# Another set-up and another order of the first pairs in a fused graph-network kernel

**Profiler page.** The page is one execution under the profiler, slowest core; times in us unless marked ns, Lnnn a source line. Parts: engine busy times, 40 slices in busy tenths (PEclk is TensorE's granted clock), DMA queues, the critical chain, the costliest instruction groups (busy, mean ns, idle before and its releaser), DMA issues.

```text
span 831.3 us, 20996 instructions
## 1 busy us (share of the span) xinstructions
PE 813.2 (98%) x6219; PEld 772.2 (93%) x6219; DVE 706.2 (85%) x2001; ACT 692.9 (83%) x1673; POOL 537.4 (65%) x591
## 2 busy tenths in 40 slices
PE   7899999999999999999999999999999999999996
PEld 6799999999999999999999999999999999999995
DVE  5898888898888888888888888888888888888772
ACT  4788888888888888888888888888888888888774
POOL 3376766766666666676676666766666666676653
PEclk9999999999999999999999999999999999999999
DMA  7244344344344334334334334344344344344201
GB/s 196 53 90 104 89 97 102 90 96 93 100 96 102 93 93 109 87 93 113 83 93 114 83 92 103 90 96 107 87 95 104 89 96 108 84 98 103 47 26 39
DMA packets 245064, 77.54 MB, mean 93 GB/s; under 512 B 202324, under 2 KB 237016, under 8 KB 244952
## 3 DMA queue, kind: packets, MB, share of 16 engines
q1 hardware_dynamic: 243864, 75.16, 37.8%
q10 hardware_dynamic: 1088, 1.05, 0.4%
HBM read 43.39 MB, written 32.77 MB: 92 GB/s over the span
## 4 chain that ended last, share of the span: by engine, by line
PE 92%; DVE 3%; issue 2%; ACT 1%; POOL 1%; DMA 1%; ACTq 0%; DVEq 0%; POOLq 0%
PE bank L991 42%; PE bank_p L991 36%; PE bank_turned L991 7%; PE bank_T L991 5%; PE bank_T L1010 2%; DMA w_raw<-in_L_gnn_Wk 1%; DVE stats L693 0%; POOL y__lo L392 0%; DVE hb L822 0%; POOL w_p_lo L422 0%; DVE alpha L766 0%; ACT y_full L616 0%; POOL rstd L383 0%; DVE y_lo L687 0%; ACT y_hi L571 0%
## 5 line engine op out<-in xcount | busy, mean ns | idle before, releaser
L392 POOL TENSOR_TENSOR y__lo<-y_full,y__hi 128x256 fp32r<-128x256 f32 x256 | 209.9, 840 | 177.0 <-ACT y_full L616 177.0
L991 PE MATMUL bank_p<-w_p_hi,h0T_hi 128*128 128x258 f32 (+1 forms) x512 | 175.7, 360 | 2.3 <-POOL w_p_lo L422 2.2
L991 PE MATMUL bank_p<-w_p_lo,h0T_hi 128*128 128x258 f32 (+1 forms) x512 | 165.2, 338 | 0.0
L383 POOL TENSOR_TENSOR rstd<-veps,minus_half 128x2 f32<-128x2 f32 x128 | 89.6, 700 | 98.4 <-DVE veps L710 98.2
L616 ACT ACTIVATE y__hi<-bank,bias_col 128x256 fp32r<-128x256 f32 x256 | 121.4, 474 | 30.9 <-PE bank L991 30.8
L991 PE MATMUL bank_p<-w_p_hi,h0T_lo 128*128 128x258 f32 (+1 forms) x512 | 142.6, 340 | 0.0
L991 PE MATMUL bank<-w_gcn_hi,y__hi 128*128 128x256 f32 x512 | 130.2, 290 | 2.2 <-ACT y__hi L616 1.3
L991 PE MATMUL bank<-w_gcn_lo,y__hi 128*128 128x256 f32 x512 | 123.6, 277 | 0.0
L616 ACT ACTIVATE y_full<-bank,bias_col 128x256 f32<-128x256 f32 x256 | 121.4, 474 | 0.0
L402 POOL TENSOR_TENSOR x1b<-x,bias_out 128x512 f32<-128x512 f32 x64 | 110.0, 1719 | 0.0
L991 PEld LDWEIGHTS bank_p<-w_p_hi,h0T_hi 128*128 128x128 f32 x512 | 96.5, 189 | 9.1 <-POOL w_p_lo L422 1.7
(11 more groups left out here) (100 smaller groups left out, 2216.1 us busy)
## 6 DMA issues: line engine op xcount, KB each, us to landing
x_in<-in_x SPq DMA_DIRECT2D x64, 256.0 KB, 2.9
x_new<-x_out SPq DMA_DIRECT2D x64, 256.0 KB, 2.2
h_rows<-h SPq DMA_DIRECT2D x61, 256.0 KB, 2.0
h_blocks<-h_rows SPq DMA_DIRECT2D x244, 64.0 KB, 2.5
adj_blocks<-in_adj SPq DMA_DIRECT2D x256, 32.0 KB, 2.0
w_raw<-in_L_gnn_Wk ACTq DMA_DIRECT2D x3, 256.0 KB, 6.9
w_raw<-in_L_gnn_W SPq DMA_DIRECT2D x3, 256.0 KB, 3.8
wv_raw<-in_L_gnn_Wv ACTq DMA_DIRECT2D x1, 256.0 KB, 3.9
```

The source lines that it names most:

```text
L383: pool.tensor_tensor(rstd[n][k % 2][:], veps[n][k % 2][:], minus_half[:], ALU.pow)\
L392: pool.tensor_tensor(y[n][1][:, c], y_full[n][:, c], plain(y[n][0][:, c]), ALU.subtract)\
L991: return pe.matmul(dst, stationary, moving, start=start, stop=stop, skip_group_check=True)
```

**Old kernel.**

- time, median of 3 runs: 832.94 us (832.87 to 833.06)
- span of the profiled execution: 831.3 us
- TensorE matmul busy: 813.2 us (98%)
- VectorE busy: 706.2 us (85%)
- ScalarE busy: 692.9 us (83%)
- GpSimd busy: 537.4 us (65%)
- chain that ended last, by engine: PE 92%, DVE 3%, issue 2%, ACT 1%, POOL 1%, DMA 1%
- granted TensorE clock, all 40 slices: 9 (90% or more)

**Task.**

```
h = relu(layernorm(x))
# layer 0: attention scores weight the adjacency, then three hops
Xw = h @ Wv + bv
sj, si = Xw @ aw[:d, 0], Xw @ aw[d:, 0]
e = leaky_relu(sj[:, None, :] + si[:, :, None] + ab[0], 0.2)
T = A * exp(e); T = T / (sum(T, -1) + 1e-12)
H = 0
for k in range(3): H += Xk @ Wk[k] + bk[k]; Xk = T @ Xk      # X0 = h
x = x + relu(H)
# layer 1: three graph convolutions
h = relu(layernorm(x))
x = x + gcn(relu(gcn(relu(gcn(h, W1, b1)), W2, b2)), W3, b3)  # gcn(h, W, b) = A @ (h @ W) + b
```

**Change tried.** The score row is loaded once and spread over the partitions by a TensorE product with ones; the score constant is summed by TensorE from the two vectors laid out in columns. The first pair's x comes in two loads from two queues, one of which stands ahead of the weights. The first norm subtracts the mean on VectorE and scales on ScalarE. VectorE makes the low part of the second of two projection weights. In the first round some work is put in another order. The diff without declarations:

```diff
-BUSY_FIRST, BUSY_BEFORE, BUSY_BETWEEN, BUSY_SCORES, BUSY_SUMS, BUSY_TAIL = 11, 14, 6, 4, 8, 8
+BUSY_FIRST, BUSY_BEFORE, BUSY_BETWEEN, BUSY_SCORES, BUSY_SUMS, BUSY_TAIL = 8, 6, 4, 2, 4, 8
 # sync
-            load_x(0)
-            sp.dma_start(aw_bc[:], aw.rearrange("(h d) o -> o h d", h=2).to_broadcast([P, 2, D]))\
-              .then_inc(score_weights_in, 16)
-            sp.dma_start(bv_bc[:], row(bv).to_broadcast([P, D])).then_inc(score_consts_in, 16)
+            sp.dma_start(x_in[0][:, 0, :], x[0]).then_inc(first_x_landed, 16)
+            sp.dma_start(aw_row[:], aw.rearrange("f o -> o f")).then_inc(score_row_in, 16)
             sp.dma_start(ab_bc[:], row(ab).to_broadcast([P, 1])).then_inc(score_consts_in, 16)
+            sp.dma_start(bv_cols[:], bv.rearrange("(c p) -> p c", p=P),
+                         allow_slow_non_contiguous=True).then_inc(score_consts_in, 16)
+            sp.dma_start(aw_cols[:], aw.rearrange("(h c p) o -> p h (c o)", h=2, p=P),
+                         allow_slow_non_contiguous=True).then_inc(score_consts_in, 16)
 # gpsimd
-            for n in range(2):
-                cols = slice(n * D, (n + 1) * D)
-                k_weights_low(2 + n, n, w_p01[0][:, :, cols], w_p01[1][:, :, cols], p01_weights_cut)
+            k_weights_low(2, 0, w_p01[0][:, :, 0:D], w_p01[1][:, :, 0:D], p01_weights_cut)
 # scalar
+            act.dma_start(x_in[0][:, 1, :], x[1]).then_inc(first_x_landed, 16)
             act.dma_start(wv_raw[:], Wv.rearrange("(c p) d -> p c d", p=P)).then_inc(score_weights_in, 16)
...
-            first_norm(0, 0)
+            def very_first_norm():
+                act.wait_ge(rstd_made[0], 1)
+                act.wait_ge(shift_made[0], 1)
+                for g in range(G):
+                    last = act.activation(h0[0][:, g, :], hb[0][:, g, :], ACT.Relu, scale=rstd[0][0][:, g:g + 1])
+                last.then_inc(norm_made[0], 1)
             act.wait_ge(p2_weights_in, 16)
             act.activation(w_p2[0][:, :, 0:D], w_raw[:, 2], ACT.Copy).then_inc(k_weights_hi, 1)
+            very_first_norm()
...
                     exponentials(a, k)
-                    if first(i):
-                        first_norm(1, 1)
...
                     aT_high(a, k)
+                if first(i):
+                    first_norm(1, 1)
...
                     hT_high(1, 1)
-                    gcn_weights_high((0,))
                     biases_copied()
...
                 if first(i):
+                    gcn_weights_high((0,))
                     first_norm(2, 2)
 # vector
-                dve.wait_ge(score_consts_in, 16 * 2)
-                for h in range(2):
-                    dot(bva[:, h:h + 1], bv_bc[:], aw_bc[:, h, :], 4 + h, bva_made)
...
+                dve.wait_ge(score_const_summed, 1)
+                dve.tensor_scalar(half_c[:], bank_2[:, 0:1], ab_bc[:], 0.5, ALU.add, ALU.mult)\
+                   .then_inc(half_c_made, 1)
+            def centre_first():
+                dve.wait_ge(mv_made[0], 1)
+                for g in range(G):
+                    last = dve.tensor_scalar(hb[0][:, g, :], x_in[0][:, g, :], mv[0][0][:, g, 0:1], None,
+                                             ALU.subtract)
+                last.then_inc(shift_made[0], 1)
+            def second_p01_weights_low():
+                dve.wait_ge(k_weights_hi, 3)
+                low(w_p01[1][:, :, D:2 * D], w_raw[:, 1], w_p01[0][:, :, D:2 * D], p01_weights_cut)
...
-            shift(0, 0, 0)
-            dve.wait_ge(score_weights_in, 16 * 2)
+            centre_first()
+            dve.wait_ge(score_weights_in, 16)
+            dve.wait_ge(score_row_spread, 1)
             for c in range(C):
                 for h in range(2):
-                    dot(wva[:, c, h:h + 1], wv_raw[:, c, :], aw_bc[:, h, :], 2 * c + h, wva_made)
+                    dot(wva[:, c, h:h + 1], wv_raw[:, c, :], bank_3[:, h * D:(h + 1) * D], 2 * c + h, wva_made)
...
                 hT_low(0, 0)
                 score_constant()
+                second_p01_weights_low()
                 x_statistics(1, 1)
                 moments(0, 1, 1, lambda: None)
                 guard_variance(0, 1, 1)
                 turn_adj(0, 0)
+                attention(0, 0)
                 shift(0, 1, 1)
                 p2_low(0, 0)
-                attention(0, 0)
                 aT_low(0, 0)
 # tensor
+            def spread_score_row():
+                pe.wait_ge(row_ones_made, 1)
+                pe.wait_ge(score_row_in, 16)
+                matmul(bank_3[:, 0:2 * D], ones[0:1, :], aw_row[:], True, True).then_inc(score_row_spread, 1)
+            def sum_score_constant():
+                pe.wait_ge(score_consts_in, 16 * 3)
+                for c in range(C):
+                    for h in range(2):
+                        last = matmul(bank_2[:, 0:1], bv_cols[:, c:c + 1].to_broadcast([P, P]), aw_cols[:, h, c:c + 1],
+                                      c == 0 and h == 0, c == C - 1 and h == 1)
+                last.then_inc(score_const_summed, 1)
             keep_busy(BUSY_FIRST)
+            spread_score_row()
             keep_busy(BUSY_BEFORE)
+            sum_score_constant()
...
-                if first(i):
-                    turn_h(1, 1)
                 if a is not None:
                     p01_product(a, k, 1, (1,))
                     ap_product(a, k)
                 if first(i):
+                    turn_h(1, 1)
+                    pe.wait_ge(wva_made, 2 * C)
                     pe.wait_ge(bias_rows_in, 16 * 2)
```

More of the change, by code:

```diff
@@ L95, in gnn_kernel @@
         wva = sb("wva", [P, C, 2])
-        aw_bc = sb("aw_bc", [P, 2, D])
-        bv_bc = sb("bv_bc", [P, D])
+        aw_row = sb("aw_row", [1, 2 * D])
+        aw_cols = sb("aw_cols", [P, 2, C])
+        bv_cols = sb("bv_cols", [P, C])
         ab_bc = sb("ab_bc", [P, 1])
@@ L101, in gnn_kernel @@
         ones = sb("ones", [K, P])
-        bva = sb("bva", [P, 2])
         half_c = sb("half_c", [P, 1])
-        c_sum = sb("c_sum", [P, 2])
         bias_h = sb("bias_h", [P, D])
@@ L170, in gnn_kernel @@
         score_weights_in = sem("score_weights_in")
-        score_consts_in = sem("score_consts_in")
+        score_row_in, score_row_spread = sem("score_row_in"), sem("score_row_spread")
+        score_consts_in, score_const_summed = sem("score_consts_in"), sem("score_const_summed")
         bias_rows_in = sem("bias_rows_in")
@@ L182, in gnn_kernel @@
         half_c_made = sem("half_c_made")
-        wva_made, bva_made, c_summed = sem("wva_made"), sem("bva_made"), sem("c_summed")
+        wva_made = sem("wva_made")
+        first_x_landed = sem("first_x_landed")
         k_weights_hi = sem("k_weights_hi")
@@ L713, in x_statistics @@
             def x_statistics(i, k):
-                dve.wait_ge(x_landed[i % X_SLOTS], 16 * (i // X_SLOTS + 1))
+                if first(i):
+                    dve.wait_ge(first_x_landed, 16 * G)
+                else:
+                    dve.wait_ge(x_landed[i % X_SLOTS], 16 * (i // X_SLOTS + (i % X_SLOTS > 0)))
                 statistics(0, i, k, x_in[i % X_SLOTS])
```

**Estimate beforehand.** After the start TensorE was taken to bound the kernel, so only the first round's handover could move the end: 1.3 + 0.3 - 0.85, some 0.75 us gained. Forecast 832.2 us, range 831.0 to 833.4 us.

**After the run.** New time over old: 1.0014, so close to no change.

| | before | after |
|---|---|---|
| time, median of 20 runs each | 833.44 us (832.87 to 835.28) | 834.86 us (833.84 to 835.91) |
| ratio to before | | 1.0014 (95% interval 1.0008 to 1.002) |
| span of the profiled execution | 831.3 us | 832.9 us |
| TensorE matmul busy | 813.2 us | 816.4 us |
| VectorE, ScalarE, GpSimd busy | 706.2, 692.9, 537.4 us | 706.2, 693.2, 537.8 us |

The change made the kernel slower, by 0.08 to 0.2%. The profile shows where: by the start of the steady rounds, which take 12.44 us each, it is 2.47 us behind.

The account below looks back on a forecast made before the run.

Parts of the forecast that it names:

- The shorter first norm brings the first product forward, which the weights hide.: First round: an earlier first product gains nothing, since the projection product waits for its weights anyway; no size given.
- The forecast gain of 1.3 us: Start of the projection product: about 1.3 us sooner, with its weights' low parts made on GpSimd and VectorE side by side.
- The late columns: Strongest way to a slower end: column loads delay the first turning, weights land 1.5 us later; about 833.7 us.
- The order of turning: Second pair's turning, copy and low part in series behind the attention product, about 1.95 us; order costs about 0.85 us.
- the closing of the turning's gap: First round: the product ends 0.3 us sooner because the second pair's turning no longer interrupts it.
- an estimate of 0 to 0.8 us sooner: Landing of the last projection weights, with the broadcast loads gone but half of x ahead in their queue.
- VectorE's low part: Set-up: VectorE's low part runs beside GpSimd's of about 1.26 us, which ends near 12.95 us.

Follow-up runs that it names:

- all five kernels with the change: The changed kernel (1.0014 of before) and, from it: sum moved 0.9989; 14 transposes 1.0001; both 0.9977; second pair's norm and turning put back 1.0027.

**Why the prediction was wrong.**

**The cause.** The changed kernel is slower because of two new things on TensorE in the first 16 us. The sum of the score constant stands ahead of the first pair's turning and waits for its late column loads, and the matmuls that follow run at half speed, since fewer transposes run ahead of them. With the sum moved off the path alone, the steady rounds (from 57.48 us on in the kernel before, 59.95 us in the changed one) began 2.71 us sooner than in the changed kernel, and the time fell from 1.0014 to 0.9989 of the kernel before. With 14 transposes of the identity instead of 6 alone they began 2.13 us sooner, at 1.0001. With both, 3.19 us sooner, and the kernel ran at 0.9977 of the kernel before (0.9967 to 0.9987), 831.72 us against 833.37 us. The two kernels with the sum moved leave the part bv times aw out of the constant that the scores take, so they price the wait and don't replace the changed kernel.

**Where the 2.47 us lie.** The product with the two projection weights starts 1.75 us later (14.26 to 16.01 us), from there to VectorE's guard of the attention's sum it takes 0.43 us longer, and from that guard to the steady rounds 0.29 us longer (38.45 us against 38.16 us). These last 0.25 to 0.29 us stand in all five kernels with the change; no run took them away, so their cause is open.

**The step that failed: "The shorter first norm brings the first product forward, which the weights hide."** The norm hardly came forward, from 7.94 us to 7.88 us at its end, as ScalarE now casts the third weights ahead of it. The product it feeds did not: it began at 12.52 us instead of 9.97 us. TensorE's stream is in order, and the sum stood ahead of the turning, so the turning inherited its wait: 1.74 us idle until the columns landed at 8.97 us, and 1.86 us for eight one-column products. From there the weights hid nothing. The last of them landed near 8.7 us, but ScalarE casts the last two behind the copy of the first turned pair, from 12.36 us on, so even the weights were late through this: they were all cut at 14.91 us, and TensorE came to them at 16.01 us. The forecast gain of 1.3 us from weights cut on two engines became a loss of 1.75 us at that product.

**The late columns** stood in the prediction as the strongest way to a slower end, with the weights landing 1.5 us later and a price of 833.7 us, but not in its sum. TensorE did wait for them ahead of the turning; the weights landed about 2.2 us sooner, not later (10.96 to 8.7 us). The rows before had the warning: the three loads that stood behind x in that queue took 5.3, 6.2 and 7.4 us to land, the last of them of 0.5 KB:

```profile
ab_bc<-in_L_gnn_ab SPq DMA_DIRECT2D x1, 0.5 KB, 7.4
```

The trace after has 785 more packets under 512 B up to 24 us, near the 768 elements of the two column loads. The Trainium skill, on the page DMA: Bandwidth & Descriptors, in Rules for kernel authors, says that a load whose last dimension is strided becomes one descriptor per element; the packet counts here agree. No run loads the columns in another way, so that they land late for this reason is not shown.

**The step that was missing: the clock.** Nothing in the prediction priced the fewer transposes. The kernel before:

```profile
1.65 4.87 PE L1169 MATMUL bank_p<-ident 128*128 128x128 f32 x25 [1.65 <-POOL ident L374]
...
10.16 0.28 PE L991 MATMUL bank_p<-w_p_lo,h0T_hi 128*128 128x258 f32 x1
...
10.28 0.28 PE L991 MATMUL bank_p<-w_p_hi,h0T_hi 128*128 128x258 f32 x1
```

And the kernel after:

```profile
1.66 1.97 PE L1189 MATMUL bank_p<-ident 128*128 128x128 f32 x8 [1.66 <-POOL ident L377]
...
3.76 2.04 PE L1011 MATMUL bank<-aw_row,ones 1*128 1x512 f32 x2
```

In the kernel before, TensorE ran 25 transposes in a row from 1.65 us on, and the matmuls of 258 columns that came later stood 0.12 us apart, though it too idled 1.48 us ahead of the first turning. After the change it ran 8, then 2.04 us of products with a single row, then 6, and then idled 1.74 us; the same matmuls stood 0.21 to 0.22 us apart from 12.90 us to 14.40 us, and the first product took 2.78 us on the chain. With 14 transposes instead of the 6, and nothing else changed, they stood 0.12 us apart and the product took 1.72 us. Here 258 columns in 0.215 us are 1.2 columns per ns, which fits the level of 1.2 GHz; in 0.12 us they are 2.15 per ns, close to that of 2.4 GHz. The profile's clock column reads 1.00 in both stretches, so the clock is read from these distances. The Trainium skill, TensorE: Matmul & The Clock Gate, Part 1, describes a gate that passes the full clock or half of it by how busy the engine has lately been; the two distances here agree.

**The order of turning.** The prediction held that the second pair's turning, copy and low part, now in series behind the product with the attention, would cost about 0.85 us, and that the closing of the turning's gap would give 0.3 us, so 0.55 us net. This counts the 0.3 us twice: its own figures, 1.95 us less 0.83 us less 0.3 us, give 0.82 us net, and with 1.3 us at the start a gain of 0.48 us, not 0.75 us. Measured, from the projection product to the guard of the sum the changed kernel takes 5.49 us (16.01 to 21.50) against 5.06 us before (14.26 to 19.32): 0.43 us. The series is there as described, but takes 1.72 us instead of 1.95 us, and the product with the attention ends 0.46 us sooner after its start instead of 0.3 us.

**The sum without the two losses.** With the sum moved and 14 transposes, the projection product starts 1.58 us sooner than before, and the steady rounds begin 0.72 us sooner; the prediction had 1.3 us and 0.75 us. The net agrees by luck. The start gained more, as the last weights had landed near 8.5 us instead of 10.96 us (an estimate of 0 to 0.8 us sooner stood there). What is given back was larger too, 0.86 us for 0.55 us: 0.60 us up to the guard and 0.26 us behind it, where the prediction had nothing.

**VectorE's low part** of the second projection weight was to run beside GpSimd's and not end after it. It took 1.37 us, where VectorE's low part of a turned pair took 0.69 us, and ended 0.55 us after GpSimd's. In the changed kernel TensorE came later still and this cost nothing; in the kernel with the sum moved and 14 transposes it set the start of the product (12.62 us, product at 12.68 us).

**From the rounds to the end.** The 2.47 us at the start of the steady rounds are 1.6 us in the two spans, 831.3 and 832.9 us. The profiled execution of the kernel before lost 0.87 us once on its way, when its rounds of 12.44 us slipped at 494 us (next section but one). In the profiled executions of the changed kernel and of the four others made from it no round slips: the last round starts 746.4 us after the first in each, 747.27 us in the kernel before. Whether their other executions lose the same is open. The measured ratio, 1.0014, is 1.2 us.

**What to carry to other kernels.**

In an in-order engine, work that is cheap and needed late still costs what its wait costs, if it is put ahead of work that is needed early: look up where each new wait stands in the stream, not only how long the work takes. Filler matmuls are part of the timing; when they are cut, price the following matmuls at the lower clock. And loads of few bytes in single elements can land as late as large ones (here 1 and 2 KB in 4.9 and 6.5 us, beside loads of 256 KB in 4.8 to 6.0 us): put them where nothing early waits for them.

**What the runs showed that was not expected.**

Some VectorE operations that read only SBUF, the subtraction of two tensors above all, and a GpSimd operation seem to exclude each other here. Four rows of the kernel before, one round apart:

```profile
494.30 1.30 POOL L402 TENSOR_TENSOR x1b<-x,bias_out 128x512 f32<-128x512 f32 x1
...
494.33 1.83 DVE L687 TENSOR_TENSOR y_lo<-y_full,y_hi 128x512 fp32r<-128x512 f32 x1
...
507.51 0.69 DVE L687 TENSOR_TENSOR y_lo<-y_full,y_hi 128x512 fp32r<-128x512 f32 x1
...
507.61 1.75 POOL L402 TENSOR_TENSOR x1b<-x,bias_out 128x512 f32<-128x512 f32 x1
```

Whichever starts second takes longer, and it ends after the first by about its own work: VectorE's low part at 496.16 us, 0.56 us behind GpSimd's 495.60 us; GpSimd's sum 1.75 instead of 1.30 us. At 494 us VectorE lost by 0.03 us, and TensorE waited for it; by the chain of waits that is where the 0.87 us went. The same stands in the set-up: the low part of 1.37 us that starts at 13.54 us ends at 14.91 us, 0.55 us after GpSimd's (13.06 + 1.30 = 14.36), in all five kernels with the change this low part takes 1.36 to 1.38 us, and a cast of four columns that takes 0.17 us in the kernel before took 0.99 us beside GpSimd's first low part. A VectorE low part that reads PSUM ran beside GpSimd at its usual 0.69 us (at 493.55 us, GpSimd busy from 493.05 to 494.35 us). Nor does it hold for every operation that reads SBUF alone: in the kernel before, the statistics of the norm took the same 0.75 us beside GpSimd as at 4.34 us without it.

```profile
11.42 0.75 DVE L693 BATCH_NORM_STATS2 stats<-x_in 128x6 f32<-128x256 f32 x2
...
11.69 2.51 POOL L422 TENSOR_TENSOR w_p_lo<-w_raw,w_p_hi 128x512 fp32r<-128x512 f32 x2 [1.86 <-ACT w_p_hi L503]
```

No run took one of the two away, so the exclusion is read from the rows, not tested.
